# Linear attention of a four-layer block: key and value projection on row tiles, fp32 sums over tokens on column tiles

### What does this kernel compute?

```python
MIDC = 32; HEADS = 8; HEADC = MIDC // HEADS; EPS = 1e-05
def _layernorm(t, w, b):
    mean = t.mean(-1, keepdims=True)
    std = jnp.std(t, axis=-1, ddof=1, keepdims=True)
    return w * ((t - mean) / (std + EPS)) + b
...
xf = x.transpose(0, 2, 3, 1).reshape(B, N, C)
qkv = xf @ qkv_w.T + qkv_b
...
k = _layernorm(k, kln_w, kln_b)
v = _layernorm(v, vln_w, vln_b)
kv = jnp.einsum('bhnd,bhne->bhde', k, v) / N
av = jnp.einsum('bhnd,bhde->bhne', q, kv)
...
h1 = jax.nn.gelu(rf @ o1_w.T + o1_b, approximate=False)
h2 = h1 @ o2_w.T + o2_b
return h2.transpose(0, 3, 1, 2) + bias0
```

### What does the change do?

Keys and values are projected by pairs of images: the stationary operand is 64 partitions by 128 tokens, the moving one a 64x128 weight, two of them on the two halves of the rows. Keys are not scaled: the inverse deviations of key and value are multiplied, and only the values are scaled by the product. The fp16 split is gone; the sums over tokens are fp32 matmuls with 64-column stationary tiles, on the two halves of the columns. Columns with the inverse deviations go along as moving operand, for the terms with the normalisations' biases. There are five groups (2, 2, 2, 1, 1 chunks) instead of four, all squares are ScalarE's, the projection runs three chunks behind the normalisation instead of two, and products with constants are made ahead of the sums. GpSimd keeps only the addition to x.

```diff
-kvs = arena[:, 0:2 * S].rearrange("p (t c) -> p t c", t=NT)
+kvs = arena[:, 0:2 * S].rearrange("p (t c) -> p t c", c=P)
+GN = 2 * P // L2D // 2
+GV = P // L2D // 2
+GW = P // 2 + GV
+rhs = arena[:, 2 * S:2 * S + 2 * NT * GW].rearrange("p (t c) -> p t c", c=GW)
+std = dft_sb[:, 0:2 * NT * GN].rearrange("p (t c) -> p t c", c=GN)
...
+GROUPS = ((0, 2, 0, 0), (2, 2, 1, 0), (4, 2, 0, 0), (6, 1, 1, 0), (7, 1, 1, 1024))
+CONST_KBM, CONSTS = 2, 9
+E_T, E_SV, E_CF, E_RP, E_QB = 2, 3, 4, 5, 6
+HALVES = ((0, 64), (64, 128))
...
-        for p in (2 * j, 2 * j + 1):
-            if p < 2:
-                x_wait(pe, 4, 6 + p)
-            else:
-                pe.wait_ge(sem("d_ev"), p - 1)
-            for t in range(2):
-                at = (2 * p + t) * 128
-                mm = nc.tensor.matmul(bank[6 + p % 2][:, t * 2 * P:(t + 1) * 2 * P], xn[:, at:at + 128], kvw, start=True, stop=True)
-            mm.then_inc(sem("d_kv"), 1)
-    ln_tensor(pe, 4, lambda j: project(j - 2) if j >= 2 else None)
-    project(NCH - 1)
-    pe.wait_ge(sem("d_ev"), NP2)
-    pe.wait_ge(sem("ones16"), 1)
-    for t in range(NT):
-        g = t // (2 * GRP)
-        if t % (2 * GRP) == 0:
-            pe.wait_ge(sem("d_lo"), g + 1) if g < NG2 - 1 else pe.wait_ge(sem("d_lo3"), 1)
-        first, last = t == 0, t == NT - 1
-        k, v, kl, vl = kvh[:, t, 0:P], kvh[:, t, P:2 * P], kvl[:, t, 0:P], kvl[:, t, P:2 * P]
-        nc.tensor.matmul(bank[4][:, 0:P], k, v, start=first, stop=False)
-        nc.tensor.matmul(bank[4][:, 0:P], k, vl, start=False, stop=False)
-        nc.tensor.matmul(bank[6][:, 0:1], k, ones16[:, 0:1], start=first, stop=False)
-        nc.tensor.matmul(bank[4][:, 0:P], kl, v, start=False, stop=last)
-        nc.tensor.matmul(bank[6][:, 0:1], kl, ones16[:, 0:1], start=False, stop=last)
-        nc.tensor.matmul(bank[5][:, 0:P], ones16, v, start=first, stop=False)
-        mm = nc.tensor.matmul(bank[5][:, 0:P], ones16, vl, start=False, stop=last)
+        if j == 0:
+            x_wait(pe, 4, 7)
+        elif j < 6:
+            pe.wait_ge(sem("d_ev"), 2 * j)
+        for t in range(4):
+            at = (4 * j + t) * 128
+            for h, (lo, hi) in enumerate(HALVES):
+                mm = nc.tensor.matmul(kv_bank(j, h)[:, t * P:(t + 1) * P], xn[lo:hi, at:at + 128], kvw[lo:hi, :], start=True, stop=True)
+                if t == 3:
+                    mm.then_inc(sem("d_kv"), 1)
+    ln_tensor(pe, 4, lambda j: project(j - 3) if j >= 3 else None)
+    project(6)
+    project(7)
+    pe.wait_ge(sem("d_const"), CONST_KBM)
+    pe.wait_ge(sem("d_ev"), 2 * 6)
+    nc.tensor.matmul(bank[6][:, 0:P], kbm, l_("wq2"), start=True, stop=True)
+    nc.tensor.matmul(bank[6][:, P:P + 1], kbm, l_("bq2"), start=True, stop=True).then_inc(sem("d_q"), 1)
+    for g, (c, n, _, _) in enumerate(GROUPS):
+        pe.wait_ge(sem("d_r"), g + 1)
+        pe.wait_ge(sem("d_vr"), g + 1)
+        for t in range(4 * c, 4 * (c + n)):
+            first, last = t == 0, t == NT - 1
+            for h, (lo, hi) in enumerate(HALVES):
+                at = 2 * t + h
+                nc.tensor.matmul(bank[4][lo:hi, 0:GW], kvs[:, at, 0:64], rhs[:, at, :], start=first, stop=last)
+            for h, (lo, hi) in enumerate(HALVES):
+                at = 2 * t + h
+                mm = nc.tensor.matmul(bank[5][lo:hi, 0:GV], kvs[:, at, 64:128], std[:, at, GV:GN], start=first, stop=last)
     mm.then_inc(sem("d_sum"), 1)
-    pe.wait_ge(sem("d_kvm"), 1)
+    pe.wait_ge(sem("d_kvm"), 2)
     nc.tensor.matmul(bank[0][:, 0:P], kvm, l_("wq2"), start=True, stop=True).then_inc(sem("d_g"), 1)
-    nc.tensor.matmul(bank[2][:, 0:1], kvm, l_("bq2"), start=True, stop=True).then_inc(sem("d_g"), 1)
+    nc.tensor.matmul(bank[1][:, 0:1], kvm, l_("bq2"), start=True, stop=True).then_inc(sem("d_g"), 1)
     pe.wait_ge(sem("d_rT"), 1)
-    nc.tensor.matmul(bank[1][:, 0:P], rT, l_("o1"), start=True, stop=True).then_inc(sem("d_t"), 1)
+    nc.tensor.matmul(bank[3][:, 0:P], rT, l_("o1"), start=True, stop=True).then_inc(sem("d_t"), 1)
     pe.wait_ge(sem("d_rT"), 2)
-    nc.tensor.matmul(bank[3][:, 0:1], l_("o1"), cv, start=True, stop=True).then_inc(sem("d_t"), 1)
+    nc.tensor.matmul(bank[7][:, 0:1], l_("o1"), cv, start=True, stop=True).then_inc(sem("d_t"), 1)
...
 def gal_scalar(act):
-    size = 2 * P * 2 * GRP
-    n = size // L2D
     def square(g):
-        act.wait_ge(sem("d_ev"), GRP * (g + 1))
+        c, n, i, at = GROUPS[g]
+        act.wait_ge(sem("d_ev"), 2 * (c + n))
         if g >= 2:
-            act.wait_ge(sem("d_red"), g - 1)
-        nc.scalar.activation(ksq[g % 2], arena[:, g * size:(g + 1) * size], ACT.Square).then_inc(sem("d_sq"), 1)
-    def inverse(g):
-        s = std[:, g * n:(g + 1) * n]
-        act.wait_ge(sem("d_var"), g + 1)
-        nc.scalar.activation(s, s, ACT.Ln).then_inc(sem("d_std"), 1)
-        act.wait_ge(sem("d_std"), 4 * g + 1)
-        nc.scalar.activation(s, s, ACT.Exp, scale=0.5).then_inc(sem("d_std"), 1)
-        act.wait_ge(sem("d_std"), 4 * g + 2)
-        nc.scalar.activation(s, s, ACT.Ln, bias=e_("eps5")).then_inc(sem("d_std"), 1)
-        act.wait_ge(sem("d_std"), 4 * g + 3)
-        nc.scalar.activation(s, s, ACT.Exp, scale=-1.0).then_inc(sem("d_std"), 1)
-    def high(g):
-        act.wait_ge(sem("d_kh"), g + 1)
-        nc.scalar.activation(kvh[:, g * 2 * GRP:(g + 1) * 2 * GRP, :], kvs[:, g * 2 * GRP:(g + 1) * 2 * GRP, :], ACT.Copy).then_inc(sem("d_hi"), 1)
-    ln_scalar(act, 4, LN_EPS[4], lambda j: square(j // 2 - 2) if j in (4, 6) else None)
-    inverse(0)
-    square(2)
-    inverse(1)
-    square(3)
-    high(0)
-    inverse(2)
-    high(1)
-    inverse(3)
-    high(2)
-    high(3)
+            act.wait_ge(sem("d_red"), g - 1 if g < 4 else 2)
+        nc.scalar.activation(squares(g), arena[:, c * 1024:(c + n) * 1024], ACT.Square).then_inc(sem("d_sq"), 1)
+    def inverse(g, part):
+        s = of(std, g)
+        if part == 0:
+            act.wait_ge(sem("d_var"), g + 1)
+            nc.scalar.activation(s, s, ACT.Ln).then_inc(sem("d_std"), 1)
+        elif part == 1:
+            act.wait_ge(sem("d_std"), 3 * g + 1)
+            nc.scalar.activation(s, s, ACT.Exp, scale=0.5).then_inc(sem("d_std"), 1)
+        elif part == 2:
+            act.wait_ge(sem("d_std"), 3 * g + 2)
+            nc.scalar.activation(s, s, ACT.Ln, bias=e_("eps5")).then_inc(sem("d_std"), 1)
+        else:
+            act.wait_ge(sem("d_std"), 3 * g + 3)
+            nc.scalar.activation(of(rhs, g)[:, :, 64:GW], s[:, :, 0:GV], ACT.Exp, scale=-1.0).then_inc(sem("d_inv"), 1)
+            nc.scalar.activation(s[:, :, GV:GN], s[:, :, GV:GN], ACT.Exp, scale=-1.0).then_inc(sem("d_inv"), 1)
+    ln_scalar(act, 4, LN_EPS[4], lambda j: square(0) if j == 5 else square(1) if j == 7 else None)
+    for g in range(5):
+        for part in range(4):
+            inverse(g, part)
+        if g < 3:
+            square(g + 2)
...
+    def constants(j):
+        if j == 0:
+            v_.tensor_scalar(kws, l_("kln_w"), 1.0 / S, None, ALU.mult).then_inc(sem("d_const"), 1)
+            v_.tensor_scalar(kbm, l_("mask_hd"), l_("kln_b"), None, ALU.mult).then_inc(sem("d_const"), 1)
+            v_.memset(kvm, 0.0).then_inc(sem("d_const"), 1)
+        elif j == 1:
+            dve.wait_ge(sem("d_const"), 1)
+            for lo, hi in HALVES:
+                mask = l_("mask_hd")[lo:hi, lo:hi]
+                v_.scalar_tensor_tensor(wm[lo:hi, :], mask, kws[lo:hi, :], l_("vln_w")[lo:hi, 0:64], ALU.mult, ALU.mult).then_inc(sem("d_const"), 1)
+                v_.scalar_tensor_tensor(bm[lo:hi, :], mask, kws[lo:hi, :], l_("vln_b")[lo:hi, 0:64], ALU.mult, ALU.mult).then_inc(sem("d_const"), 1)
+                v_.tensor_copy(gm[lo:hi, :], by_group(mask)[:, :, 0]).then_inc(sem("d_const"), 1)
     def take(j):
-        for p in (2 * j, 2 * j + 1):
-            dve.wait_ge(sem("d_kv"), p + 1)
-            v_.tensor_tensor(kvs[:, 2 * p:2 * p + 2, :], bank[6 + p % 2].rearrange("p (t c) -> p t c", t=2),
-                             kvb.unsqueeze(1).to_broadcast([128, 2, 2 * P]), ALU.add).then_inc(sem("d_ev"), 1)
+        if j == 0:
+            dve.wait_ge(sem("d_kvb"), 1)
+        for h in range(2):
+            dve.wait_ge(sem("d_kv"), 2 * j + h + 1)
+            v_.tensor_tensor(kvs[:, 8 * j:8 * (j + 1), :].rearrange("p (t h) c -> p t h c", h=2)[:, :, h, :],
+                             kv_bank(j, h).rearrange("p (t c) -> p t c", t=4),
+                             kvb[:, h * P:(h + 1) * P].unsqueeze(1).to_broadcast([128, 4, P]), ALU.add).then_inc(sem("d_ev"), 1)
     def variance(g):
-        s = std[:, g * n:(g + 1) * n]
+        s = of(std, g)
         dve.wait_ge(sem("d_sq"), g + 1)
-        v_.tensor_reduce(s, ksq[g % 2].rearrange("p (g d) -> p g d", d=L2D), AX_X, ALU.add).then_inc(sem("d_red"), 1)
+        v_.tensor_reduce(s, squares(g).rearrange("p (t g d) -> p t g d", g=GN, d=L2D), AX_X, ALU.add).then_inc(sem("d_red"), 1)
         dve.wait_ge(sem("d_red"), g + 1)
```

(130 more changed lines are left out.)

### Where does the old version spend its time?

The page is one execution under the profiler, slowest core; times in us unless marked ns, Lnnn a source line. Parts: engine busy times, 40 slices in busy tenths (PEclk is TensorE's granted clock), DMA queues, the critical chain, the costliest instruction groups (busy, mean ns, idle before and its releaser), DMA issues.

```text
span 661.2 us, 14748 instructions
## 1 busy us (share of the span) xinstructions
PE 527.8 (80%) x6407; PEld 297.4 (45%) x6407; DVE 390.0 (59%) x601; ACT 328.8 (50%) x482; POOL 233.3 (35%) x175
## 2 busy tenths in 40 slices
PE   6687999999786868886796359944899389999865
PEld 2284566666435425535354344531123145555342
DVE  3728887888268681868748953378975300000686
ACT  4505888887578370378266733623345400002771
POOL 3414545455640005141085524203866400111400
PEclk9858999999998788998699578976899789999997
DMA  9510000000200000000000000198000798000003
GB/s 362 176 49 2 4 2 3 3 3 3 50 0 2 0 2 2 2 1 1 1 0 0 1 1 0 16 187 278 29 1 2 154 203 179 2 3 1 1 1 128
DMA packets 5680, 30.69 MB, mean 46 GB/s; under 512 B 720, under 2 KB 720, under 8 KB 3920
## 3 DMA queue, kind: packets, MB, share of 16 engines
q1 hardware_dynamic: 5616, 29.74, 16.9%
HBM read 10.46 MB, written 2.10 MB: 19 GB/s over the span
## 4 chain that ended last, share of the span: by engine, by line
PE 54%; DVE 20%; ACT 10%; DMA 6%; issue 4%; SPq 3%; POOL 2%; DVEq 0%; POOLq 0%; ACTq 0%
PE psum L1462 10%; PE psum L187 4%; PE psum L195 4%; DMA arena<-xn 4%; PE psum L330 3%; ACT rs L218 3%; PE psum L819 3%; SPq L1444 2%; PE psum L1222 2%; DVE xn L234 2%; PE psum L270 2%; PE psum L349 2%; PE psum L547 2%; PE psum L321 2%; ACT rs L220 2%
## 5 line engine op out<-in xcount | busy, mean ns | idle before, releaser
L234 DVE TENSOR_TENSOR xn<-psum,rs 128x512 f32<-128x512 f32 x56 | 38.7, 691 | 148.1 <-ACT rs L220 148.1
L530 POOL TENSOR_TENSOR arena<-arena,small 128x1024 f32<-128x1024 f32 x32 | 60.9, 1904 | 70.3 <-DVE small L499 70.3
L1462 PE MATMUL psum<-arena,w_sb 128*32 128x512 f16 (+3 forms) x1232 | 74.5, 386 | 13.2 <-DMA arena<-dft_sb 10.8
L187 PE MATMUL psum<-x_sb,ep 128*128 128x512 f32 x128 | 67.7, 621 | 6.1 <-DMA x_sb<-in_x 6.1
L195 PE MATMUL psum<-sq,ep 128*128 128x512 f32 x128 | 67.4, 608 | 2.8 <-ACT sq L212 2.8
L212 ACT ACTIVATE sq<-psum 128x512 f32<-128x512 f32 x64 | 37.5, 588 | 49.4 <-PE psum L187 49.4
L1462 PEld LDWEIGHTS psum<-arena,w_sb 128*32 128x32 f16 x1232 | 37.5, 98 | 49.5 <-issue 13.7
L218 ACT ACTIVATE rs<-psum,ep 128x512 f32<-128x512 f32 x64 | 43.8, 684 | 14.0 <-PE psum L195 13.8
L1472 ACT ACTIVATE dft_sb<-psum,lp 128x512 f32<-128x512 f32 x8 | 5.5, 688 | 81.5 <-PE psum L1462 81.5
L426 ACT ACTIVATE arena<-arena 128x1024 f32<-128x1024 f32 x32 | 33.9, 1058 | 19.5 <-POOL arena L530 18.8
L493 DVE TENSOR_TENSOR arena<-psum,bias_nm 128x1024 f32<-128x1024 f32 x32 | 39.1, 1222 | 6.6 <-PE psum L321 6.5
(11 more groups left out here) (272 smaller groups left out, 1189.2 us busy)
## 6 DMA issues: line engine op xcount, KB each, us to landing
arena<-xn SPq DMA_DIRECT2D x8, 1024.0 KB, 16.9
arena<-dft_sb SPq DMA_DIRECT2D x7, 537.8 KB, 9.4
arena<-dft_sb SPq DMA_DIRECT2D x7, 535.2 KB, 9.3
w_sb<-in_w SPq DMA_DIRECT2D x9, 256.0 KB, 4.5
lp<-in_late SPq DMA_DIRECT2D x1, 2211.0 KB, 18.8
x_sb<-in_x SPq DMA_DIRECT2D x4, 512.0 KB, 6.2
arena<-in_rel SPq DMA_DIRECT2D x1, 2048.0 KB, 12.0
out<-x_sb SPq DMA_DIRECT2D x4, 512.0 KB, 2.7
```

The costliest lines, as they stand in the source:

```text
L187: nc.tensor.matmul(bank[j % 4], e_("centre"), ch(x_sb, j), start=True, stop=True).then_inc(sem("ln_cen"), 1)
L234: nc.vector.tensor_tensor(dst(j), src(bank[j % 4]), src(ch(rs, j % 4)), ALU.mult).then_inc(sem("ln_xn"), 1)
L530: nc.gpsimd.tensor_tensor(s, s, a_mx[:, 16 * (u % 4):16 * (u % 4) + 16].unsqueeze(2).to_broadcast([128, 16, N]), ALU.subtract).then_inc(se ...
L1462: mm = nc.tensor.matmul(bank[4 + j % 4][b * C:(b + 1) * C, first * W:last * W], w[:, (dy * 2 + a) * C:(dy * 2 + a + 1) * C], img[:, y + fi ...
```

### How fast was the old version?

| | before |
|---|---|
| time, median of 3 runs | 665.75 us |
| profiled execution, its own time | 662.95 us |
| profiled execution, its span | 661.2 us |
| mean granted clock of TensorE | 0.904 |
| TensorE busy | 527.8 us (80%) |
| VectorE busy | 390.0 us (59%) |
| ScalarE busy | 328.8 us (50%) |
| GpSimd busy | 233.3 us (35%) |

### What did the forecast say?

The prediction took a chain through the engines, not one engine, to bound the linear attention. Savings of 14.5 us (sums), 1.5 us (small steps) and 3 us (normalisation and projection) made 19 us: 647 us, range 640 to 655.

### Faster or slower?

The kernel now needs 2.7% less time.

The changed kernel takes 647.72 us (median of 4 runs, 645.77 to 648.68), the kernel before 665.42 us on the same chip (4 runs, 664.55 to 666.46). The ratio is 0.973, 95% interval 0.970 to 0.976: 17.7 us less, where 647 us were forecast. Some executions of one kernel take over 1.5% longer than its fastest at a lower mean granted clock, and the ratios leave these out. The span of the profiled execution went from 661.2 to 645.0 us, TensorE's mean granted clock from 0.904 to 0.899.

What follows compares the result with a forecast made beforehand.

Steps and rivals of the forecast that it cites:

- the stretch from the last bias addition to the end of the sums: Linear attention, after the projection: without the split and with halved scaling, sums end some 19 us after it, 14.5 us saved.
- halved scaling: VectorE after the projection: the change halves the scaling; reducing 6 of 8 chunks and scaling take about 15.5 us.
- ScalarE keep up: Linear attention after the projection: ScalarE keeps up with VectorE's about 15.5 us of reductions and scaling.
- The sums' price: TensorE's sums over tokens: 256 fp32 passes at 39 ns, 10.0 us, 0.31 us a token tile, some at the lower clock.
- weight loads to be in series: Projection by row tiles: passes double and weight loads run in series, so only some 0.2 us a chunk is saved.
- the stretch of normalisation and projection: Before the sums: some 0.2 us a chunk, plus about 1.5 us from fewer VectorE waits, together 3 us saved.
- Small steps: Between the sums and the next large matmul: a shorter chain of small steps saves about 1.5 us.
- one way to a loss: Sums: fp32 passes cost 139 ns, 36 us in all; kernel about 670 us; chance of slower by over 0.2%: 0.04.

### Why the prediction of the time was right, and which of its steps were not

**The main cause: the fp16 split went, and the fp32 sums that replaced it ran on 64-column tiles.** The prediction put 14.5 us of its 19 on the stretch from the last bias addition to the end of the sums; it shrank by 16.0 us, from 33.7 to 17.65, of 16.2 us between the two spans. VectorE's last scaling ended 6.2 us sooner, and what followed it (copy to fp16, subtraction, the rest of the sums) took 1.6 us instead of 11.5. With the split removed and column tiles for the sums, but keys and values both scaled and the projection as before, the stretch took 20.6 us, 13.1 of the 16.0 us, and the kernel 657.05 us instead of 667.1 us. With the split removed and the sums on full 128-column tiles the kernel took 667.5 and 669.0 us in two of ten runs, as long as before, and 678 to 684 us in the others, one of which has the stretch at 46.3 us: without the column tiles the gain was gone. Column tiles with the split kept were not tried, so the two have no price apart.

**The scaling was not halved in time; it was set free.** The prediction said that VectorE would need about 15.5 us for what it reduces and scales after the projection, and it needed 16.0. It gave halved scaling as the reason, and it had ScalarE keep up. Four scalings of 2.20 us (8.8 us) became 6.7 us with their small products, a fifth group made the reductions and scalar steps slightly dearer (8.2 us instead of 8.0), and VectorE waited 1.1 us for ScalarE before the last group. Most of the 6.2 us that VectorE gained came from something that the prediction did not name: before, GpSimd's subtractions held up one scalar step for 1.55 us and one scaling for 3.9 us. With three such subtractions put back into the changed kernel, for which nothing in this stage waits, the sums ended 10.5 us later and the kernel took 0.988 of the time of the kernel before instead of 0.973; the steps between took 2.67, 4.73 and 5.40 us instead of 0.43, 0.42 and 1.23, and a reduction beside them kept its 2.28. The Trainium skill's page "SBUF — State Buffer", section "Who interferes with whom", states that VectorE and GpSimd share a pair of ports as an exclusive lock for a whole instruction, that scalar steps in a two-port mode and two-operand steps with both inputs in SBUF contend for it, and that a reduction never does; by those numbers the trace agrees. Scaling the keys again as well cost 2.1 us in the stretch, so that is what scaling the values alone is worth.

**The sums' price: too high for the full clock, too low for the lower one.** The prediction priced a pass at 39 ns, 0.31 us per token tile, some at the lower clock. A tile took 0.48 us at the granted clock of 0.50 and 0.25 us at full clock; 20 of the 32 ran at the lower one. The last 24 tiles took 9.0 us from 366.92 us and ended 1.6 us after the last scaling. Together the stretch took 17.65 us, where 19 were forecast.

**The projection: a step that failed.** The prediction took weight loads to be in series, so that 64-row tiles would save only about 0.2 us per chunk. They took 1.16 us instead of 1.73 for a chunk, 0.57 less. Each chunk has 16 loads of 0.19 us by their records, 3.0 us in all, and these lie within 1.00 us: the loads were not in series. Before, 7 of the 8 loads of 0.19 us took up 1.49 us, one behind the other. The Trainium skill's page "TensorE: Matmul & The Clock Gate", section "Part 3: Packing small matmuls — row/col tiling", states that a weight load overlaps with running matmuls where its row group differs; the trace agrees.

**And its gain was not collected.** The prediction gave 3 us to the stretch of normalisation and projection; it shrank by 0.68 us. Its last part, from the seventh normalised chunk to the last bias addition, did what was foreseen (11.0 us to 9.25). The part before it grew by 1.1 us (20.4 to 21.5). Three things in the code and the chain can hold it: the third chunk of lag starts the projection later, each projection waits for both bias additions of the chunk before, and six small products with constants sit in VectorE's stream just as GpSimd works on the seventh stage's kernel. Only the last was tested by itself. With those products moved behind the last scaling the stretch took 1.34 us less, 29.45 us. With two chunks of lag and the products left in place it took 4.2 us more, and there they ran against GpSimd (3.9 us instead of 1.9) and TensorE fell to its lower clock twice. Two chunks of lag with the products moved was not tried, nor was a finer wait for the bias additions, so how much of the rest each of these holds stays open.

**Small steps:** 1.24 us saved, 1.5 forecast.

**The sum.** That the time came out within 1 us is in part luck. On the two spans 1.5 us more than forecast at the sums met 2.3 us less at the projection's stretch and 0.3 us less at the small steps, and the code left alone took 1.8 us more: 16.2 us instead of 19. The medians lie 17.7 us apart. The prediction named one way to a loss, passes that cost 139 ns as full weight tiles with 32 columns do, and 670 us for the kernel. It did not come with these narrow tiles, where a pass took 31 ns at full clock and 60 ns at the lower one. With full-width tiles it did: 213 ns a pass in the traced execution, at the lower clock (1.28 us for six), and 680 us in the median of ten runs.

### What carries over to other kernels?

Before a hand-off to GpSimd is called free, look at what VectorE's two-operand and scalar steps take beside it: here 2.7 to 5.4 us each instead of 0.4 to 1.2, while reductions ran on. A split into halves of lower precision was replaced with profit here only by full-precision passes on half-width tiles; look for a form with the same tile shape in the trace, at both clocks. When an engine's passes get cheaper inside a loop that runs through all engines, count the ring of waits and not the busy time: 0.57 us less per chunk, with more lag and a few steps more in the ring, brought 0.68 us for eight chunks.

### What was not expected of the hardware?

TensorE, busy without a gap for 41.3 us with full-width fp32 passes in groups of six, stayed at the granted clock of 0.50 (1.2 GHz) to the end in the one execution of them that was traced, of 682.64 us; two of ten runs were 14 us shorter and have no trace. Before, the fp16 passes on the same data came to full clock about 3.4 and 4.7 us after they restarted, the changed kernel's narrow fp32 tiles 10 us after theirs with a pause of 0.2 us between, and narrow tiles in the kernel before, in place of its split, 5.4 us after theirs. GpSimd's 128x2048 subtraction takes 4.1 us alone and 4.4 to 4.6 us beside VectorE, so it loses little where VectorE loses all. One 64x16 copy on VectorE took 0.92 us beside GpSimd's 128x448 products and 0.16 us without GpSimd.
